# Causal scores from two-term float32r operands on the two halves of the array

### Which function is being tuned?

```python
# layer 0
Q = Q * cos + _rotate_half(Q) * sin
K = K * cos + _rotate_half(K) * sin
scores = jnp.einsum('bhqd,bhkd->bhqk', Q, K) / scale
scores = jnp.where(causal, scores, jnp.float32(-jnp.inf))
attn = jax.nn.softmax(scores, axis=-1)
out = jnp.einsum('bhqk,bhkd->bhqd', attn, V)
...
# layer 1
scores = jnp.einsum('bthd,bshd->bhts', q, k)
scores = scores * mask
attn = jax.nn.softmax(scores / T ** 0.5, axis=-1)
```

### What does the change do?

q and k are split in two terms, each rounded to float32r when it is written, and three products of terms (first by first, first by second, second by first) are stacked on 48 rows; the maxima take two rows more. Even heads lie on partitions 0 to 49, odd heads on 64 to 113, so that a score matmul uses one half of the array's rows. A unit of several heads takes heads of one side, at most two. The masks of a unit are one matmul over all 128 rows, in bfloat16, whose moving operand repeats the mask for each head. ScalarE's second split, GpSimd's second subtraction and the ones written by ScalarE go away (a DMA writes the ones), and the planner's costs follow.

```diff
-Q_PARTS = (0, 0, 1, 0, 2, 1)
-K_PARTS = (0, 1, 0, 2, 0, 1)
+Q_PARTS = (0, 0, 1)
+K_PARTS = (0, 1, 0)
 KR = len(Q_PARTS) * DH
-KM = KR + 3
+KM = KR + 2
+SIDE = P // 2
+PAIRS = HEADS // 2
...
 def max_units():
...
-            n = min(BANK // w, GH)
-            out += [(seg, qb, j, n, w, seg == 1 or qb < 4) for j in range(0, GH, n)]
+            n = min(BANK // w, GH // 2)
+            out += [(seg, qb, j, n, w, seg == 1 or qb < 4) for j in range(GH) if j < 2 or n == 1]
...
-        QS = sb("QS", [P, HEADS * T], BF16)
-        KS = sb("KS", [P, HEADS * T], BF16)
-        parts = sb("parts", [P, 3, 2, T], BF16)
+        QS = sb("QS", [P, PAIRS * T], F32R)
+        KS = sb("KS", [P, PAIRS * T], F32R)
+        parts = sb("parts", [P, 2, 2, T])
...
-                sp.dma_start(stack[row:KR:len(Q_PARTS), ot * HC * T:(ot + 1) * HC * T],
-                             parts[:, term, kind, :]).then_inc(turn.sem, 16)
+                sp.dma_start(stack[row:row + DH, ot * HC // 2 * T:(ot + 1) * HC // 2 * T].bitcast(F32),
+                             parts[side:P:2, term, kind, :]).then_inc(turn.sem, 16)
...
+            def second_part(k, c):
                 pool.wait_ge(*part1.upto(k, c + 1))
...
+                pool.tensor_tensor(part(1, k, c).bitcast(F32R), part(1, k, c), part(0, k, c), ALU.subtract).then_inc(part2.sem, 1)
...
+                act.activation(part(0, k, c).bitcast(F32R), part(1, k, c), ACT.Copy).then_inc(part1.sem, 1)
...
-                act.activation(PT[:, q % PT_SLOTS, j:j + n, 0:wd], src, ACT.Exp,
+                act.activation(PT[:, q % PT_SLOTS, j:j + 2 * n - 1:2, 0:wd], src, ACT.Exp,
...
+                side = j % 2 * SIDE
                 for q in range(n):
-                    h = (g * GH + j + q) * T
-                    mm = pe.matmul(bank[:, q * wd:(q + 1) * wd], QS[0:KR, h + qb * P:h + (qb + 1) * P],
-                                   KS[0:KR, h + seg * BANK:h + seg * BANK + wd], start=True, stop=not diag)
-                    if diag:
-                        mm = pe.matmul(bank[:, (q + 1) * wd - P:(q + 1) * wd], identb[:, :], negmask[:, :], start=False, stop=True)
+                    h = (g * GH // 2 + j // 2 + q) * T
+                    mm = pe.matmul(bank[:, q * wd:(q + 1) * wd], QS[side:side + KR, h + qb * P:h + (qb + 1) * P],
+                                   KS[side:side + KR, h + seg * BANK:h + seg * BANK + wd],
+                                   start=q == 0, stop=q == n - 1 and not diag)
+                if diag:
+                    cells = bank[:, 0:n * wd].rearrange("p (h k) -> p h k", h=n)
+                    mm = pe.matmul(cells[:, :, wd - P:wd], unit[:, SIDE:SIDE + P],
+                                   negmask[:, 0:P].unsqueeze(1).broadcast_to([P, n, P]), start=False, stop=True)
```

More of the change, by code:

```diff
@@ L6 @@
 F32 = mybir.dt.float32
+F32R = mybir.dt.float32r
 BF16 = mybir.dt.bfloat16
@@ L34 @@
 LANES = 4
-STACK = sorted(((i, kind) for i in range(len(Q_PARTS)) for kind in range(2)), key=lambda s: (Q_PARTS, K_PARTS)[s[1]][s[0]])
-STACK_TERM = [(Q_PARTS, K_PARTS)[kind][i] for i, kind in STACK]
+STACK = sorted(((i, kind, side) for i in range(len(Q_PARTS)) for kind in range(2) for side in range(2)),
+               key=lambda s: (Q_PARTS, K_PARTS)[s[1]][s[0]])
+STACK_TERM = [(Q_PARTS, K_PARTS)[kind][i] for i, kind, _ in STACK]
 NSTACK = len(STACK)
@@ L60, in exp_units @@
             w = BANK - max(kb - 4 * half, 0) * P
-            n = min(BANK // w, GH)
-            out += [(half, kb, j, n, w) for j in range(0, GH, n)]
+            n = min(BANK // w, GH // 2)
+            out += [(half, kb, j, n, w) for j in range(GH) if j < 2 or n == 1]
     return out
@@ L116, in plan @@
     job("dve", ("gate",), 600, 25e3, [("act", ("wz",))])
-    job("dve", ("init", 0), 2400, 60e3, [("sp", ("weights", 1)), ("pool", ("third", 1, NW - 1))])
+    job("dve", ("init", 0), 2400, 60e3, [("sp", ("weights", 1)), ("pool", ("rest", 1, NW - 1))])
     job("pool", ("wmax",), 13000, 60e3, [("dve", ("init", 0))])
-    for h in range(HEADS):
-        job("act", ("ones", h), 1050, 50e3 + 3e3 * h, [("act", ("second", 0, 3))] + [("act", ("ones", h - 1))] * (h > 0))
+    job("sp", ("keys",), 200, 40e3, [("sp", ("weights", 1))], 4000.0)
     job("dve", ("init", 1), 1200, 62e3, [("pool", ("wmax",))])
@@ L164, in plan @@
             job("pe", ("qk", k, c), mm(1024, 4) + 60, due, [("act", ("xT", k, 2 * hf + 1)), ("sp", ("weights", 0))], PE_LAG)
-            slot = [("pool", ("third", k, c - 2))] if c > (1 if k else 5) else [("pool", ("third", k - 1, NW - 2 + c))] if k else []
             done = (emptier(("qk", k, c)), ("qk", k, c))
             if (k, c) in ROTATED:
[L168 to L172, removed]
+                job("act", ("swap", k, c, 0), 690, due, [("pe", ("qk", k, c))] + land)
+                job("act", ("swap", k, c, 1), 690, due, [("act", ("swap", k, c, 0))])
+                job("act", ("qk", k, c), 690, due, [("act", ("swap", k, c, 1))])
                 job("pool", ("rope", k, c), 3850, due, [done])
@@ L175, in plan @@
             else:
[L176 to L180, removed]
+                job(done[0], done[1], 3100 if l == 0 else ac(512), due, [("pe", ("qk", k, c))] + land)
+            before = [("act", ("first", k, c - 1))] if c else []
+            job("act", ("first", k, c), 600, due, [done] + before)
+            before = [("pool", ("rest", k, c - 1))] if c else []
+            job("pool", ("rest", k, c), 1180, due, [("act", ("first", k, c))] + before)
         for ot in range(KC):
@@ L186, in plan @@
                 if n == STACK_TERM.index(term):
-                    need = need + [(("act", "act", "pool")[term], (("first", "second", "third")[term], k, 4 * ot + 3))]
+                    need = need + [(("act", "pool")[term], (("first", "rest")[term], k, 4 * ot + 3))]
                 job("sp", ("stack", k, ot, n), 1100, at(0.2) if ot == 0 else at(0.7), need, 3500.0)
@@ L264, in plan @@
                 free += [("pe", ("st", o // NEX // NG, o // NEX % NG, o % NEX)) for o in last_u]
-                job("pe", ("st", k, g, u), mm(n * w, 1) + 60 * n * (kb >= 4 * half), due, [("sp", ("send", k, g))] + free
-                    + ([("act", ("ones", (g + 1) * GH - 1))] if k == 0 and u == 0 else []), PE_LAG)
+                job("pe", ("st", k, g, u), sides(n, w, kb >= 4 * half), due, [("sp", ("send", k, g))] + free
+                    + ([("sp", ("keys",))] if k == 0 and u == 0 else []), PE_LAG)
                 v = PVS.index((half, kb))
@@ L414, in build, with part @@
         xT = sb("xT", [P, KC, T])
[L416 to L421, removed]
+        def part(term, k, c):
+            kind, ot, hf = chunk(c)
+            return parts[:, term, kind, hf * BANK:(hf + 1) * BANK]
         gh = sb("gh", [P, 2, FF])
@@ L437, in build @@
         floor = sb("floor", [P, GH, NT])
-        mrest = sb("mrest", [P, GH * NT])
-        nmp = sb("nmp", [P, 3, GH * NT], BF16)
-        nmT = sb("nmT", [P, P], BF16)
+        nmp = sb("nmp", [P, P])
+        nmT = sb("nmT", [SIDE, P])
         stats = sb("stats", [P, NT, 6])
@@ L455, in build @@
         ident = sb("ident", [P, P])
-        identb = sb("identb", [P, P], BF16)
-        negmask = sb("negmask", [P, P], BF16)
-        negmaskT = sb("negmaskT", [P, P], BF16)
+        unit = sb("unit", [P, 2 * P], BF16)
+        negmask = sb("negmask", [P, P + SIDE], BF16)
+        negmaskT = sb("negmaskT", [P, P + SIDE], BF16)
         strict = sb("strict", [P, P])
@@ L495, in build @@
         biased = Signal(sem("biased"), 4)
-        part1, rest1, part2, part3 = (Signal(sem(n), NW) for n in ("part1", "rest1", "part2", "part3"))
+        part1, part2 = (Signal(sem(n), NW) for n in ("part1", "part2"))
         lane = [Signal(sem(f"stack_lane{i}"), 6, step=16) for i in range(LANES)]
@@ L559, in send_stack @@
                 if n == STACK_TERM.index(term):
-                    sp.wait_ge(*(part1, part2, part3)[term].upto(k, NW // 2 * (ot + 1)))
+                    sp.wait_ge(*(part1, part2)[term].upto(k, NW // 2 * (ot + 1)))
                 if n == 0 and k:
@@ L566, in send_stack, with ones_below_keys @@
                     sp.wait_ge(*turn.upto(k, 3 * ot + n // LANES))
-                row, kind = STACK[n]
-                stack = (QS, KS)[kind]
-                sp.dma_start(stack[row:KR:len(Q_PARTS), ot * HC * T:(ot + 1) * HC * T],
-                             parts[:, term, kind, :]).then_inc(turn.sem, 16)
+                i, kind, side = STACK[n]
+                stack, row = (QS, KS)[kind], side * SIDE + i * DH
+                sp.dma_start(stack[row:row + DH, ot * HC // 2 * T:(ot + 1) * HC // 2 * T].bitcast(F32),
+                             parts[side:P:2, term, kind, :]).then_inc(turn.sem, 16)
+            def ones_below_keys():
+                sp.wait_ge(pool_c, POOL_C)
+                for side in range(2):
+                    row = side * SIDE + KR
+                    sp.dma_start(KS[row:row + KM - KR, :].bitcast(F32), ones[:, :]).then_inc(keys_ok, 16)
```

(113 more changed lines are left out.)

29 lines of the change are left out of this document (12 added, 17 removed).

### What does the profiler show before the change?

One profiled execution on the slowest core, in us unless ns is written; L12 is line 12 of the kernel. 1 busy time (PEld: TensorE's weight loads), 2 busy tenths in 40 slices (PEclk: granted clock), 3 DMA queues, 4 the chain that ended last, 5 costly groups with the idle time before them and its releaser, 6 DMA issues.

```text
span 1518.4 us, 27171 instructions
## 1 busy us (share of the span) xinstructions
PE 1450.5 (96%) x10398; PEld 814.2 (54%) x10398; DVE 1066.4 (70%) x2434; ACT 916.9 (60%) x1761; POOL 336.6 (22%) x303
## 2 busy tenths in 40 slices
PE   6799999999999999998999989999999999999997
PEld 4365455655457554654555645556554655457444
DVE  6957865778686778578667687477777678785851
ACT  3546656466665756566565565754757576664674
POOL 5333333030202202125140053500302130201000
PEclk9699999999999999999999999999999999999999
DMA  7221030300303030410300502103030300303000
GB/s 216 56 53 33 2 84 2 73 14 2 85 4 82 2 85 2 99 43 1 85 2 5 137 1 53 33 2 84 2 85 2 84 2 2 85 14 100 2 2 28
DMA packets 44096, 66.29 MB, mean 44 GB/s; under 512 B 7328, under 2 KB 18880, under 8 KB 43968
## 3 DMA queue, kind: packets, MB, share of 16 engines
q1 hardware_dynamic: 43968, 64.56, 17.8%
HBM read 9.23 MB, written 4.19 MB: 9 GB/s over the span
## 4 chain that ended last, share of the span: by engine, by line
PE 83%; DVE 9%; ACT 5%; issue 2%; POOL 1%; DMA 0%; ACTq 0%; DVEq 0%
PE WB L1111 25%; PE O L1258 16%; PE WB L1211 16%; PE ST L1236 14%; PE ST L1239 4%; PE WB L1214 3%; ACT PT L816 3%; DVE mxa L1049 2%; PE WB L1266 2%; DVE suffix L983 1%; PE WB L1136 1%; PE WB L1177 1%; DVE mxb L1049 1%; PE WB L1274 1%; DVE attn L1083 1%
## 5 line engine op out<-in xcount | busy, mean ns | idle before, releaser
L816 ACT ACTIVATE PT<-ST 128x512 f32<-128x512 f32 (+1 forms) x1216 | 625.0, 581 | 269.1 <-PE ST L1239 218.7
L1049 DVE TENSOR_REDUCE mxa<-WB 128x1 f32<-128x512 f32 (+3 forms) x864 | 528.4, 663 | 155.3 <-PE WB L1214 99.8
L1236 PE MATMUL ST<-QS,KS 99*128 99x512 bf16 (+3 forms) x1536 | 432.8, 329 | 18.8 <-ACT PT L816 14.2
L1211 PE MATMUL WB<-KS,QS 96*128 96x512 bf16 (+3 forms) x1536 | 432.1, 332 | 8.7 <-ACT proj L732 3.7
L1258 PE MATMUL O<-PT,Vaug 128*17 128x512 f32 (+3 forms) x3072 | 285.0, 489 | 4.7 <-ACT PT L816 4.0
L1049 DVE TENSOR_REDUCE mxb<-WB 128x1 f32<-128x384 f32 (+3 forms) x352 | 212.9, 635 | 48.1 <-PE WB L1214 47.6
L1236 PEld LDWEIGHTS ST<-QS,KS 99*128 99x128 bf16 x1536 | 146.7, 98 | 171.8 <-ACT PT L816 65.5
L1211 PEld LDWEIGHTS WB<-KS,QS 96*128 96x128 bf16 x1536 | 146.8, 98 | 145.7 <-DVE mxa L1049 31.5
L1214 PE MATMUL WB<-negmask,identb 128*128 128x128 bf16 x1024 | 198.9, 221 | 0.0
L1239 PE MATMUL ST<-negmaskT,identb 128*128 128x128 bf16 x1024 | 198.0, 220 | 0.0
L1258 PEld LDWEIGHTS O<-PT,Vaug 128*17 128x17 f32 x3072 | 70.4, 96 | 155.7 <-issue 102.4
(11 more groups left out here) (148 smaller groups left out, 1440.0 us busy)
## 6 DMA issues: line engine op xcount, KB each, us to landing
QS<-parts SPq DMA_DIRECT2D x96, 256.0 KB, 4.5
KS<-parts SPq DMA_DIRECT2D x96, 256.0 KB, 4.6
x<-in_x SPq DMA_DIRECT2D x4, 1024.0 KB, 5.6
out<-x SPq DMA_DIRECT2D x8, 512.0 KB, 3.0
QS<-nmT SPq DMA_DIRECT2D x32, 24.0 KB
w_q<-in_w_q SPq DMA_DIRECT2D x2, 256.0 KB, 6.0
w_k<-in_w_k SPq DMA_DIRECT2D x2, 256.0 KB, 6.0
cos<-in_cos SPq DMA_DIRECT2D x1, 512.0 KB, 5.4
```

Of the source, the lines that this page charges most:

```text
L816: act.activation(PT[:, q % PT_SLOTS, j:j + n, 0:wd], src, ACT.Exp, scale=float(SCALE[STAGES[k][1]])).then_inc(exp_done.sem, 1)
L1049: dve.tensor_reduce(dst, bank, AX.X, ALU.max).then_inc(emptied, 1)
L1211: mm = pe.matmul(bank[:, q * wd:(q + 1) * wd], QS[0:KR, h + qb * P:h + (qb + 1) * P], KS[0:KR, h + seg * BANK:h + seg * BANK + wd], start= ...
L1236: mm = pe.matmul(ST[:, o + i * wd:o + (i + 1) * wd], KS[0:KM, h + kb * P:h + (kb + 1) * P], QS[0:KM, h + q0:h + q0 + wd], start=True, stop ...
```

### What were the times without the change?

| | before |
|---|---|
| time, median of two runs | 1520.4 us |
| span of the profiled execution | 1518.4 us |
| VectorE reductions of the scores (L1049, two groups) | 528.4 + 212.9 us busy |
| ScalarE exponentials (L816) | 625.0 us busy |
| GpSimd splitting (L665 and L672) | 69.2 + 69.5 us busy |
| score matmuls, maxima (L1211) and exponentials (L1236) | 1536 each |
| mask matmuls (L1214, L1239) | 1024 each |
| granted TensorE clock over the eight stages | 0.98 to 1.00 |

### What happened to the run time?

New time over old: 1.600, so slower.

The changed kernel takes 2432.5 us (median of two runs, 2430.97 to 2434.09) against 1520.4 us: ratio 1.600, 95% interval 1.597 to 1.603. It is 912 us slower; 1385 us, between 1310 and 1465, was predicted.

The account below looks back on a forecast made before the run. The prediction took TensorE, busy 96% of the span, as the bound. From 1520 us it took 150 for score overlap and 5 for masks, and added 20 for new waits: 1385 us, 8 times in 10 between 1310 and 1465.

Parts of the forecast that it names:

- perfect overlap: Score matmuls, about 455 us of the chain: both halves fully overlapping would save 228 us; about two thirds, 150 us, was counted.
- masks keep their columns: Mask matmuls, about 105 us of the chain: their column count stays, so they save 5 us at most.
- float32r at bfloat16's pace: Score matmuls: float32r was taken to stream like bfloat16, 0.215 us for 512 columns, since each term has few bits.
- value products on 32-column parts: Trace evidence for overlap: 16 records took 1.84 us, 0.115 us each, where a whole-array float32 record took 0.5 us.
- float32r at float32's pace: Rival at score matmuls: overlapped products cost 0.5 us instead of 0.215, time about 2000 us; slower by over 2% had 0.09.

### Why was the prediction wrong?

**The main cause.** A score on one half of the array and a mask on the whole array are two row modes. At each change between them the next weights load only after the product before has run through, where they were hidden behind it before: 0.10 us each time with bfloat16 weights, 0.18 us with float32r's. It was shown from both ends. With the masks put on the half that their scores use, and nothing else edited, the changed kernel fell from 2432.5 to 1711.8 us. With 64-row masks put into the kernel before, and nothing else edited, that kernel rose from 1518.0 to 1975.1 us, and both its steps grew by 0.10 us: a 512-column product from 0.22 to 0.32, a mask from 0.06 to 0.16. The Trainium skill has the rule in "TensorEngine Tiling (Array Packing)", section "Key Properties": a change of tiling mode, not merely of the tile, drains TensorE. These runs agree and give the price, which that section does not.

**The step that failed.** The prediction knew that whole-array masks stop both halves, but sized it as a third of the hoped-for gain: 228 us of perfect overlap cut to 150. The unit it should have counted is the change of mode: 1536 masks, most of them out and back, in the trace 3412 changes against 820 with the masks on halves. A masked unit with a 512-column product took 0.43 + 0.16 us at the full clock in place of 0.22 + 0.06. For 1536 units that is an estimate of 476 us, twice the whole gain at stake, and next to a mask nothing overlaps. The prediction judged a mask by its columns ("masks keep their columns: 5 us at most") where the neighbours of the instruction decide: in the chain the masks went from 106 to 316 us, and the scores beside them from 455 to 972.

**float32r streams at nearly bfloat16's pace, but its weights load slower.** The prediction took float32r at bfloat16's pace because its terms have few bits; no row carried that. On the whole array, 512-column float32r products in a row took 0.23 to 0.24 us each, bfloat16's 0.22 us: nearly so. What the sum had no term for is the weights: 128 columns took 201 ns to load, in place of 98. The Trainium skill, "TensorE: Matmul & The Clock Gate", section "Weight-path perf modes — Fast Weight Load (FWL) and DoubleRow", says that the fast weight load is off for FP32; it does not name float32r, but the loads recorded here look like it. Pipelined, the load hides for the most part; beside a change of mode it does not: 0.43 us with float32r and 0.32 us with bfloat16. With the terms in bfloat16 and whole-array masks kept, the kernel took 1953.6 us, 479 us less. So float32r has a large share in the size of the loss, though without changes of mode around masks it costs far less: the changed kernel with masks on halves is 194 us above the kernel before, about 70 of them waits for copies (with most copies cut to a quarter of their tokens it took 1641.6 us). How the other 125 us divide among float32r's loads, the changes of mode at value products and projections, and the clock stays open.

**The clock was assumed to stay.** It fell from a mean of 0.984 to 0.748. In a stretch read step by step it went from 2.4 to 1.2 GHz behind a run of masked units, each 0.43 + 0.16 us, after which such a unit took 0.72 + 0.22 us. TensorE counted as busy all the while. An estimate of the share: a mean of 0.748 between two levels means about half of the 2429 us at 1.2 GHz, 1224 us; by the ratio of those units (0.59 to 0.94) that work would have taken 768 us at the full clock, so some 456 us went to the clock. With the 476 us of longer masked units that makes 932, against 912 measured. In that stretch the steps without pipelining came first, and runs with fewer or cheaper changes had a higher clock (0.86 with bfloat16 terms, 0.915 with masks on halves). But changes around masks are not all: with every mask left out the mean was still 0.896, about 347 us of 1667 at 1.2 GHz, where float32r products on the whole array with whole-array masks kept 0.963. Whether a half-used array lowers the clock by itself, or the changes left at other work do, is not shown. The effects more than add up: changes of mode without float32r cost 437 to 457 us, float32r on halves without changes around masks 194 us, both 912 us.

**What held.** The bound was TensorE. The halves overlap where nothing comes between: two 512-column products in 0.24 us. But even with no mask at all the kernel took 1668.5 us, and scores held about 450 us of its chain, as before: the first product behind transpositions on all rows took 0.43 us. No run shows a net gain from overlap: with masks on halves the kernel took 1711.8 us, and with float32r on the whole array, where nothing overlaps, 1710.9 us. The evidence used for the overlap, value products on 32-column parts, was sound for 16 records in a row; scores and masks alternate one by one.

**The rivals.** The road to "slower" that was named, float32r at float32's pace, did not come about; by its own numbers (455 us of scores times 0.5 / 0.215) it gives about 2120 us, not 2000. The mode change, which did come about, was not named, and slower had 0.09.

### What carries over to other kernels?

Count changes of row mode before counting columns: each exposes the load of the next weights, here 0.10 us in bfloat16 at the full clock, as much as some 230 columns at the pace of 0.22 us for 512, and 0.18 us in float32r. So halves can pay only in runs where every neighbour, masks included, uses the same mode, and in this kernel no run showed them paying. When a matmul's neighbours alternate, put the small one into the mode of the large one, even at the price of one more matmul. A busy share near 100% does not tell a pipelined TensorE from an emptied one; the time per step in the chain and the granted clock do.

### What did the runs show of the hardware that was not expected?

- A 64-row mask between 128-row products and a 128-row mask between 64-row bfloat16 products cost the same: 0.16 us for the mask and 0.32 us for the 512-column product.
- The clock fell to a mean of 0.748 while TensorE was recorded as busy 97%. The kernel before with 64-row masks had more changes (4096 against 3412) and kept 0.937; with bfloat16 terms on halves and 3412 changes it was 0.86. So the number of changes alone does not set it.
- The copies of terms carry as many bytes as before (256 KB each), yet landed in 8.5 to 8.8 us in place of 4.5 to 4.6. Two things differ: they read 4 KB from each of 64 partitions in place of 2 KB from each of 128, and write 16 neighbouring partitions in place of 16 spread over 96. With half the bytes on the same partitions (bfloat16 terms) they landed in 3.8 to 4.1 us. Which of the two slows them was not tried.
